# FFN of a transformer kernel: row normalisation from GpSimd to ScalarE, and one gate product moved between block maxima and block scales

**Trace summary.** The page is one execution under the profiler, slowest core; times in us unless marked ns, Lnnn a source line. Parts: engine busy times, 40 slices in busy tenths (PEclk is TensorE's granted clock), DMA queues, the critical chain, the costliest instruction groups (busy, mean ns, idle before and its releaser), DMA issues.

```text
span 1048.8 us, 31662 instructions
## 1 busy us (share of the span) xinstructions
PE 870.2 (83%) x13149; PEld 437.8 (42%) x13151; DVE 796.6 (76%) x1237; ACT 668.8 (64%) x1054; POOL 380.9 (36%) x515
## 2 busy tenths in 40 slices
PE   1677777799898888886788799997989899899986
PEld 1355553344444444442343233333544444454432
DVE  7997987677788788778897879796576775776734
ACT  3234331676666666563477589886788588678795
POOL 3433324215235143152314066771524434343220
PEclk9899995999999999998899799999899999999998
DMA  6900034464153262341414125362455455454054
GB/s 167 259 21 21 21 96 91 93 133 114 51 127 88 60 143 63 85 118 36 116 38 113 37 73 158 96 162 63 123 158 132 120 142 133 135 147 120 21 149 118
DMA packets 116020, 108.55 MB, mean 104 GB/s; under 512 B 14706, under 2 KB 108836, under 8 KB 115492
## 3 DMA queue, kind: packets, MB, share of 16 engines
q1 hardware_dynamic: 108772, 94.95, 35.5%
q0 software_dynamic: 7104, 11.57, 4.2%
HBM read 64.73 MB, written 48.35 MB: 108 GB/s over the span
## 4 chain that ended last, share of the span: by engine, by line
PE 48%; DVE 17%; ACT 15%; issue 9%; SPq 6%; DMA 3%; POOL 2%; ACTq 0%; DVEq 0%
PE a_psO L1321 13%; DVE a_maxes L1549 7%; ACT a_Pt L1407 6%; PE a_psS L1300 6%; PE a_psS L1280 6%; ACT a_Pt L1403 3%; PE a_psM L1256 2%; PE a_psS L1162 2%; PE a_psM L1345 2%; PE a_psM L1189 2%; PE a_psM L1265 2%; SPq L1044 2%; PE f_ps_d L823 2%; PE f_ps_g L801 1%; SPq L1062 1%
## 5 line engine op out<-in xcount | busy, mean ns | idle before, releaser
L1549 DVE TENSOR_REDUCE a_maxes<-a_psS 128x2 f32<-128x1024 f32 (+3 forms) x432 | 505.3, 1182 | 152.7 <-PE a_psS L1162 149.2
L1407 ACT ACTIVATE a_Pt<-a_psS,alpha 128x512 f32<-128x512 f32 x512 | 316.7, 694 | 79.7 <-PE a_psS L1162 78.2
L1321 PE MATMUL a_psO<-a_Pt,V 128*32 128x256 f32 (+3 forms) x3072 | 259.5, 418 | 7.8 <-ACT a_Ob L1412 3.5
L1280 PE MATMUL a_psS<-K,Q 60*64 60x512 bf16 (+3 forms) x2048 | 177.2, 360 | 52.0 <-ACT a_Pt L1403 22.4
L1403 ACT ACTIVATE a_Pt<-a_psS 128x1024 f32<-128x1024 f32 (+1 forms) x176 | 162.7, 943 | 59.9 <-PE a_psS L1162 58.2
L1300 PE MATMUL a_psS<-Q,K 63*64 63x512 bf16 (+3 forms) x2048 | 178.8, 363 | 13.5 <-DVE a_maxes L1549 8.9
L1300 PEld LDWEIGHTS a_psS<-Q,K 63*64 63x64 bf16 x2048 | 57.9, 105 | 142.1 <-issue 81.5
L1280 PEld LDWEIGHTS a_psS<-K,Q 60*64 60x64 bf16 x2048 | 60.6, 110 | 125.0 <-ACT a_Pt L1403 34.1
L1162 PE MATMUL a_psS<-dist,eye 64*64 64x64 bf16 x2048 | 104.5, 194 | 0.0
L1670 POOL DMA_INDIRECT y<-spare,r_sent_id x64 | 61.4, 959 | 115.1 <-PE a_psS L1162 106.7
L1321 PEld LDWEIGHTS a_psO<-a_Pt,V 128*32 128x32 f32 x3072 | 64.0, 109 | 90.2 <-issue 65.0
(11 more groups left out here) (245 smaller groups left out, 1265.7 us busy)
## 6 DMA issues: line engine op xcount, KB each, us to landing
stack<-parts SPq DMA_DIRECT2D x192, 128.0 KB
expert_w<-in_expert_w SPq DMA_DIRECT2D x96, 128.5 KB
Q<-stack SPq DMA_DIRECT2D x64, 192.0 KB
K<-stack SPq DMA_DIRECT2D x64, 192.0 KB
xs<-in_c_no_token SPq DMA_DIRECT2D x24, 258.0 KB, 5.9
slots_flat<-xs SPq DMA_DIRECT2D x24, 258.0 KB, 4.0
xnT<-xnT_dram SPq DMA_DIRECT2D x16, 256.0 KB, 3.2
slots_flat<-y SPq DMA_DIRECT2D x16, 256.0 KB, 4.6
```

What stands on the lines that cost most here:

```text
L1280: pe.matmul(banks[HEAD_ROWS * hf:HEAD_ROWS * (hf + 1), b, x * w:(x + 1) * w], Q[rows, k % 4, q, at:at + HEAD_ROWS], K[rows, k % 4, q, 0:w] ...
L1321: m = pe.matmul(psO[32 * j:32 * (j + 1), q0 + part * wp:q0 + (part + 1) * wp], V[:, (src - 2) // 2 % 2, kt, r, j, :], Pt[:, (nB.at(src) + ...
L1407: m = act.activation(Pt[:, u % RING, b, :], scores[:, b, :], ACT.Exp, bias=0.0, scale=n.alpha[:, h:h + 1])
L1549: dve.tensor_reduce(maxes[:, k % 2, i, :, heads[0] // 2:heads[0] // 2 + pairs], src, AX, ALU.max, negate=True).then_inc(a_free, 1)
```

**Timings so far.**

| what | value |
|---|---|
| median of 3 executions | 1051.57 us (1050.44, 1051.57, 1058.06) |
| span of the profiled execution (its own time isn't listed apart from the three) | 1048.8 us |
| busy: TensorE, VectorE, ScalarE, GpSimd | 870.2 (83%), 796.6 (76%), 668.8 (64%), 380.9 us (36%) |
| of these in the first 200 us: TensorE, VectorE, ScalarE, GpSimd | 133.47, 168.17, 68.06, 65.86 us |
| chain of waits, share of the span: PE, DVE, ACT, issue | 48%, 17%, 15%, 9% |

**Reference program.**

```python
# x: (8, 512, 128); weights w_gate, w_up: (352, 128), w_down: (128, 352)
xn = (x - mean(x)) / sqrt(var(x) + 1e-5)              # per row of 128
def fp4_quant_dequant(x):                             # blocks of 16
    xb = x.reshape(shape[:-1] + (shape[-1] // 16, 16))
    scale = max(max(abs(xb)) / 6, 1e-12)
    q = GRID[searchsorted(MID, abs(xb / scale))] * sign(xb) * scale
def ffn(xn):
    gate, up = fp4_linear(xn, w_gate), fp4_linear(xn, w_up)
    return fp4_linear(silu(gate) * up, w_down)        # both operands quantised
x = x + attention0(xn) + ffn(xn)
# then layer 1: layernorm, attention, a mixture of 32 experts
```

**Patch.** The rows are normalised by four activations of ScalarE per batch, each `rstd * x + shift` with `shift = -mean * rstd` computed by a new small VectorE operation, in place of two operations of GpSimd over the whole batch. The stage stands first in ScalarE's list of a step. On VectorE the quantisation's first function is cut in two, and for the batches 2 to 7 of x the third silu product of the batch before (tile 2) stands between the maxima and the scales; it was done after the grid. The indices of `project` on ScalarE move by one with the new stage, so its copies stay before the same stages.

```diff
-def quant_scales(dve, v, am, sc, rs, least, sem, base):
+def block_maxima(dve, v, am, sem):
     dve.tensor_reduce(am, v, AX, ALU.max, apply_absolute_value=True).then_inc(sem, 1)
+
+def block_scales(dve, am, sc, rs, least, sem, base):
     dve.wait_ge(sem, base + 1)
     dve.scalar_tensor_tensor(sc, am, ..., least, ALU.mult, ALU.max).then_inc(sem, 1)
     dve.wait_ge(sem, base + 2)
     dve.reciprocal(rs, sc).then_inc(sem, 1)
...
                 def inverse_deviations(which, first, end):
                     dve.wait_ge(sd_ready, which + 1)
                     dve.reciprocal(n.rstd[:, first:end], sd[:, first:end]).then_inc(bn_step, 1)
+                    dve.wait_ge(bn_step, (FIRST_STATS, STATS)[which] - 1)
+                    dve.scalar_tensor_tensor(shift[:, first:end], n.mean[:, first:end], -1.0, n.rstd[:, first:end],
+                                             ALU.mult, ALU.mult).then_inc(bn_step, 1)
...
-                def scales(w, b, p):
-                    dve.wait_ge(*((S["normed"], 2 * b + 2) if w == "x" else (S["h_ready"], NT * b + NT)))
+                def scales(w, b, p, meanwhile=None):
+                    dve.wait_ge(*((S["normed"], b + 1) if w == "x" else (S["h_ready"], NT * b + NT)))
+                    block_maxima(dve, blocks(buf[w + "v"][:, p]), buf[w + "am"][:], S[w + "_grid"])
+                    if meanwhile is not None:
+                        meanwhile()
                     if b:
                         dve.wait_ge(S[w + "_q"], b)
-                    quant_scales(dve, blocks(buf[w + "v"][:, p]), ...
+                    block_scales(dve, buf[w + "am"][:], ...
...
                     if b != 1:
-                        scales("x", b, p)
+                        scales("x", b, p, (lambda: multiply(b - 1, 1 - p, (2,))) if b else None)
                         grid("x", b, p)
...
                 def sm_rest(b, p):
-                    multiply(b, p, (2, 3))
+                    multiply(b, p, (3,) if 1 <= b < SEQS - 1 else (2, 3))
...
+                def normalise(b, p):                      # ScalarE
+                    if b in (0, 2):
+                        act.wait_ge(bn_step, STATS if b else FIRST_STATS)
+                    if b >= 2:
+                        act.wait_ge(S["xn_turned"], b - 1)
+                        act.wait_ge(S["x_grid"], QUANT_STEPS * (b - 1))
+                    for i in range(NT):
+                        t = b * NT + i
+                        m = act.activation(buf["xv"][:, p, i * D:(i + 1) * D], n.x[:, t, :], ACT.Identity,
+                                           bias=shift[:, t:t + 1], scale=n.rstd[:, t:t + 1])
+                    m.then_inc(S["normed"], 1)
...
-                run_ffn_steps([(1, a5), (-1, add), (1, a5_rest), (0, a10), (2, a1_rest)], project)
+                run_ffn_steps([(2, normalise), (1, a5), (-1, add), (1, a5_rest), (0, a10), (2, a1_rest)], project)
...
-                def nx(b, p):                             # GpSimd
...
-                    pool.tensor_tensor(xv, n.x[:, tiles, :], bc(n.mean[:, tiles], D), ALU.subtract).then_inc(S["normed"], 1)
-                    pool.wait_ge(S["normed"], 2 * b + 1)
-                    pool.tensor_tensor(xv, xv, bc(n.rstd[:, tiles], D), ALU.mult).then_inc(S["normed"], 1)
...
-                run_ffn_steps([(2, nx), (0, scale_h), (2, scale_x)], between)
+                run_ffn_steps([(0, scale_h), (2, scale_x)], between)
...
                 def p1(b, p):                             # TensorE
-                    pe.wait_ge(S["normed"], 2 * b + 2)
+                    pe.wait_ge(S["normed"], b + 1)
```

More of the change, by code:

```diff
@@ L435, in first_layer_ffn @@
         least = n.sb("f_least", [P, HW // BLK], ctx=c)
-        dm, m2, sd = (n.sb("bn_" + x, [P, TILES], ctx=c) for x in ("dm", "m2", "sd"))
+        dm, m2, sd, shift = (n.sb("bn_" + x, [P, TILES], ctx=c) for x in ("dm", "m2", "sd", "shift"))
         wguT = n.sb("wguT", [P, 2 * FF], ctx=c)
@@ L476, in first_layer_ffn @@
         FIRST = 2 * NT
-        FIRST_STATS = FIRST + 8
-        STATS = FIRST_STATS + TILES - FIRST + 8
+        FIRST_STATS = FIRST + 9
+        STATS = FIRST_STATS + TILES - FIRST + 9
         with nc.Block() as block:
@@ L570, in inverse_deviations @@
                     dve.reciprocal(n.rstd[:, first:end], sd[:, first:end]).then_inc(bn_step, 1)
-                def scales(w, b, p):
-                    dve.wait_ge(*((S["normed"], 2 * b + 2) if w == "x" else (S["h_ready"], NT * b + NT)))
+                    dve.wait_ge(bn_step, (FIRST_STATS, STATS)[which] - 1)
[6 more added lines that the diff above has]
+                        meanwhile()
                     if b:
                         dve.wait_ge(S[w + "_q"], b)
-                    quant_scales(dve, blocks(buf[w + "v"][:, p]), buf[w + "am"][:], buf[w + "sc"][:],
+                    block_scales(dve, buf[w + "am"][:], buf[w + "sc"][:],
                                  buf[w + "rs"][:], least[:, 0:buf[w + "sc"].shape[1]], S[w + "_grid"], QUANT_STEPS * b)
@@ L623, in _ @@
                 dve.wait_ge(w_loaded, 16 * 7)
-                quant_scales(dve, blocks(w), w_am, w_sc, w_rs, least[:, 0:W // BLK], w_gridded, 0)
+                block_maxima(dve, blocks(w), w_am, w_gridded)
+                block_scales(dve, w_am, w_sc, w_rs, least[:, 0:W // BLK], w_gridded, 0)
                 inverse_deviations(0, 0, FIRST)
@@ L639, in a1_rest @@
                     act.activation(xnT[:, p, :], ps_n[:], ACT.Copy).then_inc(S["xn_kept"], 1)
+                def normalise(b, p):
[9 more added lines that the diff above has]
+                    m.then_inc(S["normed"], 1)
                 def deviations(done, first, end):
-                    act.wait_ge(bn_step, done - 1)
+                    act.wait_ge(bn_step, done - 2)
                     act.activation(sd[:, first:end], m2[:, first:end], ACT.Sqrt).then_inc(sd_ready, 1)
@@ L680, in project @@
                 def project(it, at):
-                    if (it, at) == (LATENT_AT, 0):
+                    if (it, at) == (LATENT_AT, 1):
                         act.wait_ge(ident_loaded, 16)
@@ L685, in project @@
                         act.activation(n.aw[0]["q"][:], n.aw[0]["q"][:], ACT.Copy, scale=SCALE).then_inc(q_prepared, 1)
-                    if (it, at) == (LATENT_AT, 3):
+                    if (it, at) == (LATENT_AT, 4):
                         act.wait_ge(projected, 1)
                         act.activation(n.ckv[:, 0, :], ps_n[0:LATENT, :], ACT.Copy).then_inc(projection_kept, 1)
-                    if it in (Q_AT, K_AT) and at in (0, 2, 3):
-                        which, part = it - Q_AT, (0, 2, 3).index(at)
+                    if it in (Q_AT, K_AT) and at in (1, 3, 4):
+                        which, part = it - Q_AT, (1, 3, 4).index(at)
                         act.wait_ge(projected, 2 + 3 * which + part)
@@ L708, in _ @@
                 act.activation(wdT[0:rem, 2, :], ps_h[0:rem, 2 * D:3 * D], ACT.Copy).then_inc(w_kept, 1)
-                run_ffn_steps([(1, a5), (-1, add), (1, a5_rest), (0, a10), (2, a1_rest)], project)
+                run_ffn_steps([(2, normalise), (1, a5), (-1, add), (1, a5_rest), (0, a10), (2, a1_rest)], project)
             @block.gpsimd
             def _(pool):
-                def nx(b, p):
[L714 to L720, removed]
-                    pool.tensor_tensor(xv, n.x[:, tiles, :], bc(n.mean[:, tiles], D), ALU.subtract).then_inc(S["normed"], 1)
-                    pool.wait_ge(S["normed"], 2 * b + 1)
-                    pool.tensor_tensor(xv, xv, bc(n.rstd[:, tiles], D), ALU.mult).then_inc(S["normed"], 1)
                 def scale(w, b, p, turned):
```

**Predicted.** In the FFN, the first 160 us, a VectorE chain sets the pace for 46 us, then mostly TensorE's steps alternating with ScalarE's copies. Sum: -1.2 - 1.4 + 2.6 + 0.9 + 1.0, roughly +2 us; 1053.5 us, range 1047 to 1060.

**After the run.** Change in run time: +0.59%.

| what | before | after |
|---|---|---|
| median of 18 executions each | 1057.97 us | 1061.68 us |
| lowest | 1050.44 us | 1054.40 us |
| ratio, 95% interval | | 1.0059 (1.0039 to 1.0079), +6.2 us (4.1 to 8.4) |
| span of the profiled execution (its own time) | 1048.8 us | 1057.9 us (1059.85 us) |

The change makes the kernel about 0.6% slower by the ratio. The 18 executions of the kernel before have a median 6.4 us above that of the three known ahead of the prediction.

The account below looks back on a forecast made before the run.

Parts of the forecast that it names:

- Four normalising activations: At the FFN's start on ScalarE, behind the weight copies: 0.28 us each for a similar tile, overlapping, an estimated 0.9 us.
- The weights 1.2 us earlier: FFN start: the weights' grid on VectorE, undisturbed by GpSimd, loses 1.4 us less; the new shift operation takes about 0.2.
- charged the start 2.6 us: FFN start: activations behind the weight copies end near 22.6 us; x's first maxima stood at 20.02, so 2.6 us lost.
- a term of 0.9: A +0.9 in the sum, unassigned there; the text puts 0.8 to 0.9 us per later batch between xnT and xqT copies.
- the 1.0 for the steps: Later FFN batches: three steps pay for the activations, VectorE's relief pays most back in two; about 1 us net.
- Which steps pay: Later FFN batches: three steps pay 0.8 to 0.9 us; activations are hidden only where projections make ScalarE wait anyway.
- What comes back: VectorE in the FFN, undisturbed by GpSimd: 1.4 us in the weights' grid, another 1.4 us in a later pair.
- VectorE's relief: FFN steps: shorter scale waits on VectorE pay back most of the cost in two of three paying steps.
- The third product, moved between maxima and scales and counted as zero: FFN steps on VectorE: the product waits for its silu where the scales waited for GpSimd; size zero.
- A table load with each activation: ScalarE, between silu and identity: some 1.3 us, twice per eight batches, about 1072 us; slower by over 1% had 0.08.
- The level it was added to: Whole kernel: the base time before the change, three known executions with median 1051.57 us, under the forecast's roughly +2 us.

**Why the prediction was wrong.**

The forecast was +2 us, no change within 1%, at 1053.5 us with a range up to 1060. Measured: +6.2 us by the ratio (4.1 to 8.4), +3.7 us between the medians, and 1061.68 us. The change stayed within 1%, but the time lies above the range. Of the 8.2 us between forecast and measured median, 6.4 are the base that the forecast was added to and 1.8 the change.

**The main cause of the slowdown is the place that normalising got in ScalarE's list.** With the first batch normalised ahead of the weight copies the ratio to the kernel before went from 1.0059 to 0.9991 (0.9959 to 1.0023), and with all batches also moved into ScalarE's idle time ahead of the copy of the transposed normalised rows to 0.9942 (0.9915 to 0.9969), with the same activations doing the same work. At like clock, by a straight line through the executions of all kernels, the estimates are +6.3, +2.4 and -3.2 us.

- **Four normalising activations, estimated at 0.9 us: the step of the sum that failed. They took 1.65 us.** Each took 0.48 us, where a 128x128 activation with a constant scale takes 0.30 us in the same traces. The estimate came from a copy of 96x128 (0.28 us); the new ones read a scale and a shift per partition. The page ScalarE: Activation LUTs of the Trainium skill, section What ACT_TABLE_LOAD costs, gives 186 ns plus 0.833 ns per element and about 93 ns for each pointer operand; the estimate from that is 0.48 us for 128 columns and two pointers, and the trace agrees. The start therefore lost 3.08 us (x's first maxima at 23.10 for 20.02 us) and not 2.6, and each step that paid lost 1.54 us and not 0.8 to 0.9. Less what came back, the steps cost some 3.0 us at like clocks, by the starts of the copies in the two traces, and not about 1.
- **"The weights 1.2 us earlier": counted twice.** The sum took 1.2 us off, and then charged the start 2.6 us, a figure that already had the weights earlier. It also has a term of 0.9 beside the 1.0 for the steps, and does not say which it is. If it is one more step, the terms without the double count add up to +3.1 us; if it is the start's activations or a step that the 1.0 holds already, to +2.2, and the sum came near +2 by luck, as two slips cancel. The traces show 3.1 - 1.4 + 3.0, or +4.7 us. The 1.2 us itself was close: the first transpose of the weights starts at 18.85 us for 20.25, 1.40 us earlier.
- **Which steps pay: right.** Between the starts of ScalarE's copies of the transposed rows, the normalised and then the quantised ones, three steps went from 0.89, 0.49 and 0.49 us to 2.44, 2.03 and 2.03; the two with projections from 2.31 and 2.40 to 2.51, where the activations are hidden behind a wait that was there.
- **What comes back: right for the h grid, in part for the steps.** The rounding grid of h (silu times the up projection), two operations that GpSimd's normalising had disturbed, gave 1.43 us for 1.4. VectorE's relief was to pay most of the cost back in two of the three paying steps; it paid 0.6 us in one (15.04 us before, 17.49 after, of which 1.53 are a stretch at 1.2 GHz and 1.54 the activations). A further 1.3 us came where nothing is paid: from batch 6 to 7 a step fell from 15.74 to 14.43 us. The Trainium skill's page GPSIMD Engine Reference, section 1. Specifications, says that GpSimd shares its SBUF interfaces with VectorE; the operations that went from 1.46 to 0.74 us and from 2.04 to 1.33 us when GpSimd's fell away agree.
- **The third product, moved between maxima and scales and counted as zero: right in size, not in its reason.** With it put back behind the grid, the ratio was 1.0052 (1.0022 to 1.0082) against 1.0059, which leaves room for some 3 us either way; at like clock the two differ by an estimated 0.4 us (1.6 either way). The reason was that VectorE would wait for silu where it had waited for GpSimd. But that wait was gone without the move too: in one step the scales took 0.19 us with the product put back, 0.18 with it in between and 1.07 in the kernel before.
- **A table load with each activation, named as the way to "slower": did not happen.** Identity stands between silu calls without one, four activations in 1.63 us.
- **The level it was added to: what put the time outside the range.** The three known times of before had a median of 1051.57 us, 18 have 1057.97; the ratio on the old base is 1057.8 us, inside the range. A range of 6.5 us either side had to hold the change and a base whose three times already spread over 7.6 us.

In the FFN the traces give 2.92 us, and an estimated 4.7 us with the stretches at 1.2 GHz taken out. That lies inside the 4.1 to 8.4 by the ratio, so the FFN alone can account for the slowdown; whether something behind it adds to the 6.2 of the point is open. In the kernel before, three VectorE operations that put 3.4 us in ahead of x's first maxima cost 0.07% (-0.15 to +0.29%), and at like clock an estimated 2.8 us (1.3 to 4.3): a late start isn't amplified in attention, and at like clock it costs about its length.

**What to carry to other kernels.**

What an operation costs on a less busy engine is decided by its place in that engine's list, not by the busy share: look for what the list waits for just ahead of the new place, and for the copy that somebody waits for just behind it. Here one position cost 0.6% and another, one batch ahead in a stretch where ScalarE was idle for 4.4 us, gained 0.6%. When a term of the sum is derived with another already inside it, write the sum as start times of one landmark, so that nothing enters twice. And a base of three executions is thin: here the three spread over 7.6 us, more than the change.

**What the runs showed of the hardware.**

- An activation with per-partition scale and shift over 128 columns is mostly fixed time here. Groups of ScalarE in the kernel after, 100 to 120 us (count, then busy us, mean ns):

```profile
L660 ACT ACTIVATE f_xv<-x,bn_shift,rstd 128x128 f32<-128x128 f32 x4 | 1.6, 480 | 0.0
...
L672 ACT ACTIVATE f_xqT<-f_ps_x 128x512 f32<-128x512 f32 x1 | 0.6, 576 | 0.0
```

  Four times the columns cost only 96 ns more, where the narrow one reads two pointers and the wide one none. Between 0.30 us for 128 columns and 0.58 for 512, both without pointers, 128 columns make some 0.1 us, an estimate, as one reads SBUF and the other PSUM; so some 0.4 of the 0.48 us do not depend on the columns.
- The spread between executions of one program goes with TensorE's clock: of the 18 of the kernel after, the fastest (1054.40 us) had a mean granted clock of 0.959 and the slowest (1066.43 us) 0.944. The stretches at 1.2 GHz fell partly at other places of the FFN in each of the traces, and those on the chain cost 1.5 to 1.7 us each, so a landmark from one profile is good to some 3 us only.
